# Cross-attention and FP4 feed-forward on one core: x's halves transposed apart, q from two products of fp16 pairs

## The chip, the cores and the metric

One Trainium2 chip, of which the kernel uses 1 core. The metric is the device time of one execution in microseconds: 1689.21 us, the median of 3 runs (1687.62 to 1690.19).

## The reference

x is (4, 2048, 512), the context (4, 77, 512), weights 512x512 for attention and 1408x512 for the feed-forward part, all float32.

```python
x = x + attention(layernorm(x), ctx, ctx, mask, Wq, bq, Wk, bk, Wv, bv, Wo, bo)   # 16 heads of 32, 77 keys
x = x + ffn(layernorm(x))
# ffn: h = silu(fp4(x) @ fp4(w_gate).T) * (fp4(x) @ fp4(w_up).T);  out = fp4(h) @ fp4(w_down).T
# fp4: blocks of 16 along the last dimension, scale = max|block| / 6, each value snapped to the E2M1 grid, times scale
```

Nothing is rounded but by fp4. The kernel therefore works with pairs of 16-bit numbers (a high part and the rest) wherever TensorE multiplies.

## The kernel before, in words

The 8192 rows of x are 64 tiles of 128 rows. A tile passes through six steps in order: first norm (tile m), queries, scores and softmax (n), weighted values (b), output projection, residual, second norm and quantization (a), gate and up products with silu (f), quantization of h (d), down product and result (e). In one iteration of the main loop each step works on another tile, so that seven tiles are in flight: e, d, f, a, b, n, m are s-2 to s+4. The loop (`tiles`, with a `step` function for each engine) makes 60 iterations; `step` of the DMA queue SP counts from n instead, with the same meaning of the letters. What runs before it (weights quantized, transposed and split; tiles 0 to 3 on their way) and after it is written out by hand.

The order of work on each engine is written out, and semaphores join the engines. Nothing is reordered at run time: an engine that waits holds all that stands behind it in its `step`.

- **VectorE, step at L1688.** first_norm(m) opens the iteration; then h's quantization (`top`, `scale_h`, `row_top`, `row_inverse`, `divide` on 128x1408), `q_low`, the low half of the normed x (`half_low(xn_h)`), the two `maximum` of the scores, `residual` and second norm of tile a, `h_chunk(f, 0)`, `snap` and `rescale_h`, `probabilities_low(n, 0)`, `tile_out(e)`, x's quantization (`top(xj)` ... `rescale(xj)`), `probabilities_low(n, 1)`, and last the low halves of o, x and h between the other `h_chunk`s.
- **ScalarE, step at L1224.** `q_high`, `masked`, `normed` and `normed_high` (m), `h_codes(d)`, which waits for `divide(hj)`, `silu_chunk(f, 0)`, 16 exponentials with the copy `probabilities_high(n, 0)` after the 12th, a second copy `probabilities_again(n, 0)`, `normed_second(a)`, for which `top(xj)` on VectorE waits, and the rest. Exponential and silu need different function tables, so two table loads stand in each iteration.
- **TensorE, step at L910.** `queries(n)`, `clear_scores`, gate and up chunk 0, `scores(n)`, `projection(a)`, `down(e)`, chunk 1, `weighted_values(b)`, chunks 2 and 3. A query group is one matmul with the bias and 4 x 3 products of bf16 pairs (high*high, high*low, low*high).
- **SP.** All transfers of the loop, among them the transposing DMAs that bring the normed x (128x2x512), o, the quantized x, the probabilities (two pairs) and h (128x2x1408) from row to column layout, each one instruction for both halves. The order is load_x1(e), load_x(m+1), the normed x, mask, store_x1(a), load_residual(a+1), store_out(e), probabilities pair 0, quantized x (L441), o, h, probabilities pair 1. A transfer whose semaphore is not there holds the ones behind it.
- **GpSimd.** residual plus bias, both rsqrt of the norms, and scales of h.

x1_new holds the residual of one tile: `residual(a)` waits until the preceding tile's `store_x1` has landed. Gate and up chunk 0 of tile f needs that tile's quantized x transposed, and all four `h_chunk` of the preceding tile done, since chunks share PSUM banks.

In the part ahead of the loop, TensorE transposes 512x512 weights, ScalarE copies the high halves out of PSUM and VectorE computes the low ones (`fills`); between them ScalarE squares and sums w_down, w_gate and w_up (`scan`, 12 pieces), from which a power of two scales w_down (DOWN) and w_gate and w_up (GATE_UP). k and v go to DRAM and return for each batch.

## Time and profile before

| | |
|---|---|
| median of 3 runs | 1689.21 us |
| the profiled execution | 1687.9 us, of which its span is 1686.1 us |
| TensorE matmuls | 1458.9 us busy, 87% |
| VectorE | 1488.0 us busy, 88% |
| ScalarE | 1263.8 us busy, 75% |
| GpSimd | 393.8 us busy, 23% |
| DMA | 272.71 MB in 718018 packets |
| mean granted TensorE clock | 0.966 of full speed |

Busy times are of one profiled execution. A matmul's and an instruction's duration overlaps its follower's start by some tens of nanoseconds, so the distance between two starts ("pitch") is what an instruction costs its engine. Times in rows are microseconds from the span's start unless marked ns; L777 is line 777 of the kernel. "idle before <-" is time in which the engine stood still ahead of an instruction and what ended it.

### The profile page before, as it was taken

The page shows a single profiled execution, that of the slowest core. Times are in us where ns is not written, and L with a number is a line of the kernel's source. Part 1 is how long each engine was busy: PE and PEld are TensorE (multiplying, and loading weights), DVE is VectorE, ACT ScalarE, POOL GpSimd, SP SyncE. Part 2 cuts the span into 40 slices and gives each one's busy share as a digit, 9 for nine tenths or more (in the row PEclk, how much of TensorE's full clock was granted, in tenths as well). Part 3 has the DMA queues.
Part 4 walks back from the last instruction along what each step waited for, and adds up shares of the span by engine and source line. Part 5 has one row for each costly group of instructions (what it writes and reads, how often), then busy time and mean ns, then how long its engine had stood idle before and what let it go on. Part 6 is the DMA issues. An engine that isn't in the chain of part 4 may idle for free.

```text
span 1686.1 us, 43867 instructions
## 1 busy us (share of the span) xinstructions
PE 1458.9 (87%) x15235; PEld 936.0 (56%) x15300; DVE 1488.0 (88%) x2436; ACT 1263.8 (75%) x2415; POOL 393.8 (23%) x635
## 2 busy tenths in 40 slices
PE   3655799999999999999999999999999999999686
PEld 3343455665556555566555666556665566655443
DVE  5799699999999999999999999999999999999775
ACT  4666677788777887778877788777787777887531
POOL 5232222222222222222222122221212212122120
PEclk7876899999999999999999999999999999999999
DMA  7545687777786777777777767787777777677624
GB/s 250 198 127 121 120 167 167 160 162 176 165 179 160 162 173 172 168 158 160 174 178 172 157 160 167 173 173 156 166 169 177 173 159 161 161 178 163 141 74 95
DMA packets 718018, 272.71 MB, mean 162 GB/s; under 512 B 667578, under 2 KB 669526, under 8 KB 717982
## 3 DMA queue, kind: packets, MB, share of 16 engines
q1 hardware_dynamic: 716814, 272.06, 70.3%
q10 hardware_dynamic: 1168, 0.20, 0.1%
q8 instruction: 19, 0.31, 0.1%
q14 instruction: 17, 0.14, 0.0%
HBM read 73.75 MB, written 34.86 MB: 64 GB/s over the span
## 4 chain that ended last, share of the span: by engine, by line
DVE 37%; ACT 33%; issue 18%; DMA 4%; PE 3%; another core or an unknown queue 1%; DVEq 1%; ACTq 1%; SPq 1%; POOL 0%; POOLq 0%
ACT probs L1147 12%; DVE h_room L1495 7%; DVE h_sc L1459 6%; ACT h_room L1213 5%; ACT p_h L1170 5%; ACT L1147 5%; DVE h_room L1648 4%; ACT silu_g L1141 3%; DVE h_sc L1491 3%; ACT q_room L1205 3%; DVE x_sc L1459 3%; DVE q_room L1628 3%; DVE ln_stats L1612 2%; PE psum L777 2%
## 5 line engine op out<-in xcount | busy, mean ns | idle before, releaser
L851 PE MATMUL psum<-wguT,t_room 128*128 128x352 f16 x4096 | 647.5, 314 | 94.5 <-DMA t_room<-halves 78.5
L851 PEld LDWEIGHTS psum<-wguT,t_room 128*128 128x128 f16 x4096 | 392.5, 98 | 318.5 <-issue 86.7
L777 PE MATMUL psum<-wdT,ph_room 128*128 128x512 f16 x1408 | 317.6, 382 | 8.5 <-DMA ph_room<-h_room 4.3
L1147 ACT ACTIVATE probs<-psum,neg_max 128x77 f32<-128x77 f32 x1024 | 234.8, 350 | 4.9 <-DVE neg_max L1654 4.2
L777 PEld LDWEIGHTS psum<-wdT,ph_room 128*128 128x128 f16 x1408 | 138.3, 98 | 177.4 <-issue 9.4
L686 POOL TENSOR_TENSOR io_room<-io_room,bo_all 128x512 f32<-128x512 f32 x64 | 82.6, 1290 | 595.9 <-DVE h_room L1648 568.7
L777 PE MATMUL psum<-t_room,wqT 128*128 128x128 bf16 x3072 | 198.4, 221 | 0.0
L777 PEld LDWEIGHTS psum<-t_room,wqT 128*128 128x128 bf16 x3072 | 187.8, 99 | 3.0
L777 PE MATMUL psum<-woT,t_room 128*128 128x512 bf16 x704 | 166.5, 386 | 12.2 <-issue 10.1
L1141 ACT ACTIVATE silu_g<-psum,w_back 128x352 f32<-128x352 f32 x256 | 139.7, 546 | 21.6 <-PE psum L851 20.7
L1065 ACT ACTIVATE h_code<-h_room 128x1408 f16<-128x1408 bf16 (+2 forms) x94 | 107.6, 1151 | 62.1 <-DVE h_room L1495 62.1
L1187 ACT ACTIVATE io_room<-io_room,ln_shift,ln_rstd 128x512 f32<-128x512 f32 x64 | 52.2, 815 | 128.7 <-POOL ln_shift L676 128.7
L1648 DVE TENSOR_TENSOR h_room<-psum,silu_g 128x352 f32<-128x352 f32 x256 | 132.9, 519 | 12.8 <-ACT silu_g L1141 12.6
L1411 DVE SCALAR_TENSOR_TENSOR h_room<-h_room 128x1408 f16<-128x1408 f16 x64 | 104.0, 1625 | 26.0 <-ACT h_room L1213 26.0
L676 POOL TENSOR_SCALAR ln_shift<-ln_mean_var,ln_rstd 128x1 f32<-128x1 f32 x128 | 117.6, 919 | 12.6
L777 PEld LDWEIGHTS psum<-woT,t_room 128*128 128x128 bf16 x768 | 71.0, 99 | 85.2 <-issue 6.3
L672 POOL TENSOR_TENSOR ln_var_eps<-ln_mean_var,eps 128x1 f32<-128x1 f32 x128 | 25.0, 196 | 395.7 <-DVE ln_mean_var L1678 338.3
L1406 DVE TENSOR_TENSOR p_h<-probs,p_h 128x624 bf16<-128x624 f32 x128 | 103.9, 812 | 15.2 <-ACT p_h L1164 15.1
L1506 DVE TENSOR_TENSOR h_room<-h_code,h_sc 128x1408 f32<-128x1408 f16 x64 | 104.0, 1625 | 6.8 <-DVE h_code L1502 0.5
L1176 ACT CAST t_room<-psum 128x512 bf16<-128x512 f32 x64 | 37.5, 586 | 89.2 <-PE psum L777 89.2
L1495 DVE SCALAR_TENSOR_TENSOR h_room<-h_room,h_sc 128x1408 f32<-128x1408 f32 x64 | 103.2, 1612 | 0.1
L1459 DVE TENSOR_REDUCE h_sc<-h_room 128x88 f32<-128x1408 f32 x64 | 102.6, 1603 | 0.1
(135 smaller groups left out, 2295.8 us busy)
## 6 DMA issues: line engine op xcount, KB each, us to landing
io_room<-in_x_dram SPq DMA_DIRECT2D x128, 256.0 KB, 2.9
x_scratch<-x_new SPq DMA_DIRECT2D x64, 256.0 KB, 2.1
x_cur<-x_scratch SPq DMA_DIRECT2D x64, 256.0 KB, 2.7
out_dram<-io_room SPq DMA_DIRECT2D x64, 256.0 KB, 2.0
t_room<-halves SPq DMA_TRANSPOSE x192, 3.4
raw<-in_L_ffn_w_down_dram SPq DMA_DIRECT2D x4, 704.0 KB, 6.8
raw<-in_L_ffn_w_gate_dram SPq DMA_DIRECT2D x11, 256.0 KB, 2.6
raw<-in_L_ffn_w_up_dram SPq DMA_DIRECT2D x11, 256.0 KB, 2.9
```

The source lines that it names most:

```text
L676: own.did(pool.tensor_scalar(shift, mean_var[:, 0:1], rstd, -1.0, ALU.mult, ALU.mult), done, value)
L777: ins = pe.matmul(dst, left(i), right(j), start=first and n == 0, stop=last and n == len(terms) - 1)
L851: ins = pe.matmul(ps[:, 0:CW], left[:, i, kc, :], wguT[:, which, j, kc, cols], start=(kc == 0 and i == HI), stop=(kc == KC - 1 and i == LO))
L1065: act.activation(dst, truncated(val), ACT.Copy, scale=CODE_SCALE).then_inc(done, 1)
L1141: act.activation(silu_g[:, c % 2, :], gate_ps[c][:, 0:CW], ACT.Silu, scale=w_back[:, GATE_UP:GATE_UP + 1]).then_inc(silu_done, 1)
L1147: ins = act.activation(probs[:, h, 0:KEYS], score_ps[:, r, g, :], ACT.Exp, bias=neg_max[:, h:h + 1])
L1406: return own.did(dve.tensor_tensor(dst, ps, high, ALU.subtract), signal, value)
L1411: return own.did(dve.scalar_tensor_tensor(dst, high, 1.0 - SPLIT, whole, ALU.mult, ALU.add), signal, value)
L1459: step_of(job, dve.tensor_reduce(job.sc[:, 0, 0:job.nb], blocks(job.src), AX_X, ALU.max, apply_absolute_value=True))
L1495: step_of(job, dve.scalar_tensor_tensor(blocks(job.val), blocks(job.src), job.gain * TIES_DOWN, spread(job.sc, 2, job.nb), ALU.mult, ALU.m ...
L1506: step_of(job, dve.tensor_tensor(blocks(job.res), blocks(job.code), spread(job.sc, row, job.nb), ALU.mult), job.done)
L1648: own.did(dve.tensor_tensor(h[:, c * CW:(c + 1) * CW], up_ps[c][:, 0:CW], silu_g[:, c % 2, :], ALU.mult), h_done, f * CHUNKS + (c + 1))
```

## The change

Four things are changed.

1. **Queries.** x's normed halves and Wq's become fp16 pairs whose low part is made so that two products (high*high and low*low, the pairing that gate, up and down already use) give the whole: 8 instead of 12 product matmuls in each of 4 groups. For that Wq is scaled by a power of two of its norm, which adds two squaring passes over the raw Wq, a scaling pass on ScalarE over it (128x2048), a third column in the norm arithmetic, a scaling of the ones row of the bias and a scaling pass on VectorE over all keys (`k_room`, 128x2464), which `k_scratch`'s store now waits for. `half_low(xn_h)` becomes `xn_rest`, one instruction of the same shape.
2. **The quantized x is transposed by halves.** Two transposing DMAs of 4 blocks of 128x128 instead of one of 8. The high one may start when chunk 3's high products of the preceding tile are done (`gu_hi`); each chunk multiplies all high parts first and then all low parts, and chunk 0 waits for the low half between the two.
3. **Orders** of the loop's `step` on ScalarE, VectorE and SP.
4. A constant `minus_ident` is made once on GpSimd and used by nothing.

TensorE's order of steps and GpSimd's loop are as before. The tail is as before but for the split transfer and its waits.

```diff
-        wqT = sb("wqT", [P, 2, KC, D], BF16)
+        wqT = sb("wqT", [P, 2, KC, D], F16)
...
-            sp.wait_ge(prep_lo, KEYS_DONE)
+            sp.wait_ge(k_scaled, 1)
             sp.dma_start(k_scratch..., k_all...).then_inc(kv_stored, 16)
...
-            def xq_transposed(a):
+            def xq_high_transposed(a):
+                after(xq_hi, a + 1)
+                after(gu_hi, a)
+                transposed(xqT[:, HI], xq_h[:, HI], xqh_loaded)
+
+            def xq_low_transposed(a):
                 after(xq_lo, a + 1)
                 after(gu_ps, a * CHUNKS)
-                transposed(xqT..., xq_h..., xqT_loaded)
+                transposed(xqT[:, LO], xq_h[:, LO], xqT_loaded)
... (SP, one iteration, new order)
                 if e is not None:
                     load_x1(e)
+                if a is not None and existing(a + 1) is not None:
+                    load_residual(a + 1)
                 ... keys and mask as before ...
+                if m is not None:
+                    normed_transposed(m)
+                if m is not None and existing(m + 1) is not None:
+                    load_x(m + 1)
+                if a is not None:
+                    xq_high_transposed(a)
+                if a is not None:
+                    xq_low_transposed(a)
+                if b is not None:
+                    o_transposed(b)
+                if d is not None:
+                    h_transposed(d)
                 if a is not None:
                     store_x1(a)
                 ... values as before ...
                 if n is not None:
                     probabilities(n, 0)
                     probabilities(n, 1)
+                if e is not None:
+                    store_out(e)
...
             def gate_up_chunk(left, c, f=None):
-                for kc in range(KC):
-                    for i, j in PAIRS:
+                for i, j in PAIRS:
+                    if f is not None:
+                        pe.wait_ge(xqh_loaded if i == HI else xqT_loaded, 16 * f + 16)
+                    for kc in range(KC):
...
                         ins = split_product(q_bank[...], lambda s: wqT[...],
-                                            lambda s: xnT[:, s, kc, :], False, kc == KC - 1)
+                                            lambda s: xnT[:, s, kc, :], False, kc == KC - 1, PAIRS)
... (ScalarE, ahead of the loop)
+                        act.activation(attn_raw[2], attn_raw[2], ACT.Identity,
+                                       scale=w_full[:, QUERY:QUERY + 1]).then_inc(wq_scaled, 1)
...
+                    if scan_after[n] == KC - 1:
+                        act.wait_ge(scanned, KC)
+                        scan_queries()
... (ScalarE, one iteration)
                     q_high(n)
                     masked(n)
+                if f is not None:
+                    silu_chunk(f, 0)
                 if m is not None:
                     normed(m)
                     normed_high(m)
                 if d is not None:
                     h_codes(d)
-                if f is not None:
-                    silu_chunk(f, 0)
                 if n is not None:
                     exponentials_first(n)
                     exponentials_second(n, range(2))
-                    probabilities_high(n, 0)
                     exponentials_second(n, range(2, GROUPS))
-                    probabilities_again(n, 0)
                 if a is not None:
                     normed_second(a)
+                if n is not None:
+                    probabilities_high(n, 0)
                 if f is not None:
                     silu_chunk(f, 1)
+                if n is not None:
+                    probabilities_high(n, 1)
                 if a is not None:
                     x_codes(a)
-                if n is not None:
-                    probabilities_high(n, 1)
+                if d is not None:
+                    h_high(d)
                 if b is not None:
                     o_high(b)
                 if f is not None:
                     silu_chunk(f, 2)
                 if a is not None:
                     xq_high(a)
                 if n is not None:
+                    probabilities_again(n, 0)
                     probabilities_again(n, 1)
-                if d is not None:
-                    h_high(d)
                 if f is not None:
                     silu_chunk(f, 3)
... (VectorE, after the keys)
+                if n == KEYS_DONE:
+                    own.after()
+                    own.did(dve.tensor_scalar(k_room, k_room, w_back[:, QUERY:QUERY + 1], None, ALU.mult), k_scaled, 1)
```

VectorE's loop order after, in one line per stretch (what moved is `q_low`, the second `maximum`, `xn_rest`, `probabilities_low(n, 0)`, `h_chunk(f, 1)`, `rescale(xj)`, `tile_out` and `h_chunk(f, 2)`):

```
first_norm(m), top(hj), q_low(n), first_norm_end(m), scale_h, row_top, row_inverse, divide(hj), maximum(n, 0),
residual(a), second_norm(a), second_norm_end(a), maximum(n, 1), h_chunk(f, 0), snap(hj), xn_rest(m), rescale_h,
top(xj), scale(xj), inverse(xj), divide(xj), probabilities_low(n, 0), sums_inverse(b), normalised(b), snap(xj),
h_chunk(f, 1), probabilities_low(n, 1), rescale(xj), tile_out(e), half_low(o_h), half_rest(xq_h), half_rest(h_h),
h_chunk(f, 2), h_chunk(f, 3)
```

## Rows read from the trace of the kernel before

**Rows 1.** Busy time by engine in one loop iteration, windows view; TensorE clock, DMA share.
```profile
core 0: us, PE busy (x) PEld busy (x) DVE busy (x) ACT busy (x) POOL busy (x), PEclk, DMA share, GB/s
821.96:845.30 23.34, 21.58 (x237) 13.83 (x234) 21.56 (x35) 18.78 (x37) 5.33 (x9) 1.00 0.76 169
```

**Rows 2.** Chain that ended last, 790 to 850: start, duration, engine, tile, line.
```profile
825.95 1.62 DVE h_room L1495
...
828.88 0.54 ACT silu_g L1141
...
835.64 0.72 ACT q_room L1205
836.38 0.70 DVE x_sc L1459
```

**Rows 3.** Timeline of ScalarE: start, busy, engine, line, operation, tiles, count, idle.
```profile
825.55 0.81 ACT L1187 ACTIVATE io_room<-io_room,ln_shift,ln_rstd 128x512 f32<-128x512 f32 x1 [2.04 <-POOL ln_shift L676]
...
827.60 1.38 ACT L1065 ACTIVATE h_code<-h_room 128x1408 f16<-128x1408 bf16 x1 [0.51 <-DVE h_room L1495]
828.88 0.54 ACT L1141 ACTIVATE silu_g<-psum,w_back 128x352 f32<-128x352 f32 x1
829.44 1.28 ACT L1147 ACT_TABLE_LOAD   x1
830.73 2.70 ACT L1147 ACTIVATE probs<-psum,neg_max 128x77 f32<-128x77 f32 x12
...
834.92 0.72 ACT L1170 CAST p_h<-probs 128x616 bf16<-128x616 f32 x1
835.51 0.84 ACT L1205 ACTIVATE q_room<-x_new,ln_shift,ln_rstd 128x512 f32<-128x512 f32 x1
```

**Rows 4.** Timeline of VectorE, the same stretch.
```profile
819.98 1.63 DVE L1411 SCALAR_TENSOR_TENSOR h_room<-h_room 128x1408 f16<-128x1408 f16 x1 [0.33 <-ACT h_room L1213]
...
825.41 0.63 DVE L1406 TENSOR_TENSOR t_room<-psum,t_room 128x512 bf16<-128x512 f32 x1
...
828.08 1.50 DVE L1654 TENSOR_REDUCE neg_max<-psum 128x8 f32<-128x616 f32 x2
...
834.20 0.81 DVE L1406 TENSOR_TENSOR p_h<-probs,p_h 128x624 bf16<-128x624 f32 x1 [0.22 <-ACT p_h L1164]
834.93 0.74 DVE L1685 SCALAR_TENSOR_TENSOR io_room<-psum,h_unscale,x_cur 128x512 f32<-128x512 f32 x1
```

**Rows 5.** Timeline of TensorE: two query groups' starts, then chunk 0.
```profile
819.43 0.22 PE L871 MATMUL psum<-ones_b,bq_rows 96*128 96x128 bf16 x1
...
820.16 0.22 PE L871 MATMUL psum<-ones_b,bq_rows 96*128 96x128 bf16 x1
...
823.34 2.56 PE L851 MATMUL psum<-wguT,t_room 128*128 128x352 f16 x16 [1.32 <-DMA t_room<-halves]
```

**Rows 6.** Timeline of the DMA queue SP: start and duration of issues.
```profile
819.88 2.66 SPq L405 DMA_TRANSPOSE t_room<-halves  x2
822.80 2.90 SPq L405 DMA_TRANSPOSE ph_room<-h_room  x1
```

**Rows 7.** DMA issues, 800 to 1000: tiles, count, KB each, us to landing.
```profile
x_scratch<-x_new SPq DMA_DIRECT2D x9, 256.0 KB, 2.1
...
t_room<-halves SPq DMA_TRANSPOSE x25, 3.4
...
ph_room<-h_room SPq DMA_TRANSPOSE x9, 4.5
```

**Rows 8.** The chain ahead of the loop: two pieces.
```profile
44.22 1.47 ACT silu_g L1081 x2
45.70 5.94 DMA h_room<-in_L_ffn_w_up_dram
```

**Rows 9.** Groups of lines: a VectorE pass over 1408 columns of 16 bits.
```profile
L1502 DVE TENSOR_SCALAR h_code<-h_code 128x1408 uint16<-128x1408 uint16 x64 | 34.5, 540 | 1.0 <-ACT h_code L1065 1.0
```

**Rows 10.** The chain behind the loop: the last tile's probabilities, pair 1.
```profile
1595.83 4.28 DMA ph_room<-p_h
```

More of the change, by code:

```diff
@@ L157, in xattn_fp4_ffn_kernel @@
         t_room = sb("t_room", [P, 4, 2, KC, P], BF16)
-        xnT, qT, oT = (t_room[:, n] for n in range(3))
+        xnT = t_room[:, 0].bitcast(F16)
+        qT, oT = (t_room[:, n] for n in range(1, 3))
         xqT = t_room[:, 3].bitcast(F16)
-        xqT_last = xnT.bitcast(F16)
+        xqT_last = xnT
         halves = sb("halves", [P, 3, 2, D], BF16)
-        xn_h, o_h = (halves[:, n] for n in range(2))
+        xn_h = halves[:, 0].bitcast(F16)
+        o_h = halves[:, 1]
         xq_h = halves[:, 2].bitcast(F16)
@@ L616, in _ @@
             own.after()
-            own.did(pool.tensor_copy(ident_b[:], ident[:]), consts_done, 1)
+            own.did(pool.tensor_copy(ident_b[:], ident[:]))
+            own.did(pool.tensor_tensor(minus_ident[:], zeros_b[:], ident[:], ALU.subtract), consts_done, 1)
             own.restart()
@@ L792, in _ @@
                         waited.add(which)
-                        pe.wait_ge(raw_sems[which], 16)
+                        pe.wait_ge(*raw_sems[which])
                     for r in range(KC):
@@ L1080, in scan, with scan_queries @@
                 at_least(act, scanned, n)
+                if n == 4:
+                    act.wait_ge(q_scanned, 2)
                 act.activation(scan_out, scan_room[n], ACT.Square,
                                accum_out=squares[:, n:n + 1]).then_inc(scanned, 1)
+            def scan_queries():
+                act.wait_ge(wq_loaded, 16)
+                whole = attn_raw[2].rearrange("p n k -> p (n k)")
+                half = KC * D // 2
+                for part in range(2):
+                    if part:
+                        act.wait_ge(q_scanned, 1)
+                    act.activation(scan_out[:, 0:half], whole[:, part * half:(part + 1) * half], ACT.Square,
+                                   accum_out=squares[:, len(SCANS) + part:len(SCANS) + part + 1]).then_inc(q_scanned, 1)
             scan_after = {WK - 1: 1, CTX - 1: 2, CTX + 1: 3, KEYS_DONE - 5: 4, KEYS_DONE - 3: 5, KEYS_DONE - 1: 6,
@@ L1439, in weight_unit @@
                 own.after()
-                if kind == DOWN:
-                    own.did(dve.tensor_scalar(w_back[:, one], w_back[:, one], 1.0 / (W_GAIN * gain), None, ALU.mult),
-                            w_scaled, kind + 1)
+                if which == 1:
+                    down, query = slice(DOWN, DOWN + 1), slice(QUERY, QUERY + 1)
+                    own.did(dve.tensor_scalar(q_gain[:], w_unit[:, query], W_GAIN * SPLIT * Q_GAIN, None, ALU.mult))
+                    own.did(dve.tensor_scalar(w_back[:, query], w_back[:, query], 1.0 / (W_GAIN * SPLIT * Q_GAIN), None,
+                                              ALU.mult))
+                    own.did(dve.tensor_scalar(w_back[:, down], w_back[:, down], 1.0 / (W_GAIN * gain), None, ALU.mult),
+                            w_scaled, 1)
+                    own.after()
+                    dve.wait_ge(consts_done, 1)
+                    own.did(dve.tensor_scalar(ones_b[:], ones_b[:], q_gain[0:3 * QUAD], None, ALU.mult), ones_ready, 1)
                 else:
@@ L1582, in _ @@
                 n += 1
+                if n == KEYS_DONE:
+                    own.after()
+                    own.did(dve.tensor_scalar(k_room, k_room, w_back[:, QUERY:QUERY + 1], None, ALU.mult), k_scaled, 1)
             own.restart()
@@ L1696, in step @@
                     top(hj)
+                if n is not None:
+                    q_low(n)
                 if m is not None:
@@ L1715, in step @@
                     second_norm_end(a)
+                if n is not None:
+                    maximum(n, 1)
                 if f is not None:
@@ L1719, in step @@
                     snap(hj)
+                if m is not None:
+                    xn_rest(m)
+                if d is not None:
                     rescale_h(hj, d)
-                if n is not None:
-                    probabilities_low(n, 0)
-                if e is not None:
-                    tile_out(e)
                 if a is not None:
@@ L1729, in step @@
                     divide(xj)
-                if f is not None:
-                    h_chunk(f, 1)
+                if n is not None:
+                    probabilities_low(n, 0)
                 if b is not None:
@@ L1736, in step @@
                     snap(xj)
-                    rescale(xj)
+                if f is not None:
+                    h_chunk(f, 1)
                 if n is not None:
                     probabilities_low(n, 1)
+                if a is not None:
+                    rescale(xj)
+                if e is not None:
+                    tile_out(e)
                 if b is not None:
                     half_low(o_h, o_sb, o_hi, o_lo, b)
-                if f is not None:
-                    h_chunk(f, 2)
                 if a is not None:
@@ L1748, in step @@
                 if f is not None:
+                    h_chunk(f, 2)
                     h_chunk(f, 3)
```

169 lines of the change are left out of this document (86 added, 83 removed).

## The prediction

> **What bounds the kernel now.** I read the page first (busy tenths, clock), then one iteration of the loop in the windows view, then the chain of waits in the same stretch, and last the timelines of ScalarE, VectorE, TensorE and SP. The page shows TensorE at nine tenths nearly throughout, which looks like a kernel bound by TensorE. The iteration from 821.96 to 845.30 says otherwise [rows 1]: it takes 23.34 us, of which TensorE is busy 21.58, VectorE 21.56 and ScalarE 18.78, at full clock. So TensorE and VectorE both have 1.8 us to spare and neither is full. The chain [rows 2] runs in a ring through VectorE and ScalarE alone: VectorE divides h (825.95), ScalarE goes on with silu, exponentials and copies to the second norm (835.64), VectorE takes x's block maxima (836.38), quantizes x, finishes the halves and comes round to the next division of h. No matmul and no transfer lies on it. TensorE's one large wait, 1.32 us ahead of chunk 0 [rows 5], is for the transposed x, which is a product of this ring.
>
> I cut the ring in three, with D0 = 821.96, where VectorE starts first_norm, as zero of the iteration:
> A, from x's maxima to the next D0: 845.30 - 836.38 = 8.92 us [rows 1, 2].
> B, from D0 to the start of ScalarE's h code: 827.60 - 821.96 = 5.64 [rows 1, 3].
> C, from there to x's maxima: 836.38 - 827.60 = 8.78 [rows 2, 3].
> The sum is 23.34, the whole iteration.
>
> **The change, part by part.**
>
> *Queries.* A group's pitch is 820.16 - 819.43 = 0.73 us for 13 matmuls [rows 5], so 0.056 each. 16 fewer per tile are 0.9 us of TensorE, 54 us over 60 iterations. Since TensorE is not on the ring, I give this nothing by itself. It does let TensorE be ready for chunk 0 earlier, which matters only if the quantized x is there.
>
> *C becomes shorter.* silu_chunk(f, 0) moves out from between the h code and the exponentials: 829.44 - 828.88 = 0.56. Two copies of probabilities leave the stretch ahead of the second norm; one has a pitch of 835.51 - 834.92 = 0.59 and the other the same shape [rows 3]. C = 8.78 - 0.56 - 1.18 = 7.04. The number of table loads stays two, so their 1.28 us [rows 3] stays in C. What is late next in C: the second `maximum` now comes after residual and norm, at about D0 + 8.7 us, while the first 8 exponentials end at 5.74 + 1.28 + 1.28 + 8 x 0.225 = 10.1 (2.70 / 12 = 0.225 each, rows 3). It is hidden by 1.4 us. The second norm's statistics have two VectorE instructions less ahead of them (one `maximum` and the low half of the normed x are behind them now), so GpSimd's rsqrt, for which the second norm waits, comes earlier than it did.
>
> *A becomes longer.* VectorE's two instructions that used to be done before x's maxima, probabilities_low(n, 0) and tile_out, are now behind them: 0.73 (834.93 - 834.20) and 0.74 [rows 4]. The wait of 0.33 for ScalarE's high half of h goes, because h_high now comes long before. x's snap now has to wait a little: x_codes follows two copies, a table load of 1.28 and a silu, and comes out about 0.15 us behind VectorE. One semaphore gap of some 0.05 closes, which leaves +0.10. A = 8.92 + 1.47 - 0.33 + 0.10 = 10.16; nearest row for the snap wait is 0.22 for p_h [rows 4], so from 0 to 0.2.
>
> *B.* The same instructions, with q_low (0.63, rows 4) moved ahead. It used to cover the latency between reciprocal and division, which now stands bare: I take +0.1 (0 to 0.15). normed(m) came at D0 + 3.59 [rows 3] after a norm that now ends one q_low (0.54 pitch) later, so normed_high, which ended 0.51 ahead of 827.60 [rows 3], at D0 + 5.13, ends at about 5.67, just ahead of the division's end. B = 5.74.
>
> The new ring is 10.16 + 5.74 + 7.04 = 22.94 us, 0.40 less. The other limits: VectorE is busy 21.56 [rows 1], with the gaps between dependent instructions some 21.9, so it would wait about 1.0 us for x's second norm. TensorE would be busy 21.58 - 0.90 = 20.7.
>
> *The split transpose.* The low half is ready when it was: xq_lo is followed by the same VectorE work up to D0. SP issued the 8-block transfer at 819.88 and chunk 0 began at 823.34, 3.46 later [rows 5, 6], at D0 + 1.38. Now the high pass starts at about D0 + 0.1 (h_chunk 3 frees the banks) and lasts 1.25, so the low half, landing near D0 + 1.2 to 1.3, is just in time. Chunk 0 ends at D0 + 2.7 rather than 3.9, and silu 0 at 3.3, before normed at 4.1: 0.8 us of cover. SP's queue carries one more issue, 2.66 for two of 8 blocks [rows 6], so some 0.1 to 0.2 more; it has gaps. The Trainium skill ("DMA: Bandwidth & Descriptors", Anatomy of one DMA) gives each DMA a fixed cost of about 2.0 us whatever its size, which speaks against splitting. If the low half paid that behind the high one it would land, as an estimate from that page, near D0 + 2.3, and eat 1.0 of 0.8 us of cover: the ring would be 23.1 instead of 22.9. The rows cannot tell it, but 8 blocks take 3.4 and 22 blocks 4.5 [rows 7], so most of it is fixed, and two in flight one behind the other (o behind x, rows 6) do land.
>
> *SP's order.* h's transfer is now ahead of store_x1 and of both pairs of probabilities, which are needed 13 us into the next iteration. h is issued from D0 to 2.95, store_x1 at about 3.2, lands at 5.3 (2.1, rows 7); residual waits for it at 5.65 + 0.75 (half of 1.50, rows 4) = 6.4. Hidden by 1.1, and a VectorE wait there is again covered by the 1.0 us that it waits later.
>
> *Ahead of the loop.* Two squaring passes on ScalarE (about 2.4 us) fall where VectorE lags; 0 to 1, I take 0.2. The scaling of Wq on 2048 columns, 2.0 us by 1.47 for 1408 [rows 8], stands ahead of the w_down and key copies and reaches the chain at scan 6 with about 1.4 us. The pass over the keys, 2464 columns, is 0.95 by 0.54 for 1408 in a fast mode [rows 9] and 2.8 by the division's 1.62 for 1408 [rows 2]; I take 1.5. It holds k_scratch's store and behind it the scan loads on which the chain then waits 5.94 us [rows 8]. Together +3.3 (1.9 to 5). The prologue's queries are off the chain; the split transfers in it cost 0.4.
>
> *Behind the loop.* TensorE waits for the last tile's pair 1, which lands 4.28 us after its issue at 1595.83 [rows 10], 3.9 after the last h_chunk. Now store_x1 and pair 0 stand ahead of it: issue at about D0 + 5.6, +1.6 us.
>
> **Sum.** Span 1686.1 - 60 x 0.40 (24.0) + 3.3 + 0.4 + 1.6 = 1667.4. Around the span lie 1.8 us (1687.9 - 1686.1), so 1669.2; the profiled run was 1.3 under the median, so 1670.
>
> **Rivals.**
>
> *VectorE becomes full.* If the ring is shorter than I make it, VectorE's 21.9 us bound. For it: it is only 1.0 under, and all moved waits are soft. Against: C is made of ScalarE work without a gap. Time: 1687.9 + 5.3 - 60 x 1.44 = 1607 fully, 1635 for half way. Chance 0.12.
>
> *The ring closes elsewhere.* Late low halves of x or normed_high, each by 0.4 us or so, give the reduction back: the iteration stays at 23.2 to 23.35, time 1686 to 1694. For it: low half and chunk 0 have 0.1 us of play, normed_high 0.07. Against: 0.8 us of cover behind chunk 0. Chance 0.12, half of it within 0.2% of before.
>
> *x1's store is late, and the kernel slower.* It now stands behind h's 22 blocks. The point from which it decides: 1.0 us of VectorE's cover and 0.40 of gain are used up when it lands after D0 + 7.8, 4.6 us after its issue. Nearest rows: 2.1 and 4.5 [rows 7], and 5.94 for a load behind a store [rows 8]. At 5.2 (lands 8.4, residual 2.0 late) the iteration is 22.94 + 1.0 = 23.9, time 1730. Against: the queue's issue, not the transfer, is the longer part of h's. Chance 0.10. The Trainium skill (same page, Queues, rings and completion order) says that a DMA's semaphore lands only after every earlier write of the same DMA engine; by that the store could signal no sooner than h has landed, D0 + 4.5 [rows 7], and not before about 6.6 if its own 2.1 came behind that: 0.2 late, still covered.
>
> *The change doesn't relieve the ring,* because ScalarE is held by a wait inside it that I don't see (mask, scores): to 1680. Chance 0.08, of which 0.06 are still faster by more than 0.2%.
>
> **Chances.** Mine, 1650 to 1682: 0.58. Faster by over 0.2% is 0.58 + 0.12 + 0.06 + 0.06 = 0.82, within 0.2% (3.4 us, about what a measurement of this kernel can tell) 0.06 + 0.01, slower 0.10 + 0.01. The range for 8 in 10, 1625 to 1692, takes in half-way relief to VectorE's bound and the ring that closes elsewhere.
>
> **What would show it.** The windows view of a loop iteration should read about 22.9 us, TensorE busy 20.7, VectorE 21.5. VectorE's x_sc should wait for ScalarE's second norm near 1.0 us, the exponentials run 16 in one piece, and TensorE's wait for t_room ahead of chunk 0 be under 0.3 (a second one inside it would show the low half late). residual with no wait for a DMA shows the store in time. The first loop iteration should begin some 3.7 us later. I am wrong if the iteration is over 23.2 or under 22.3, or if TensorE or a DMA is on the chain.

## The result, and the profile after

The changed kernel takes 1647.65 us (median of 4 runs, 1646.56 to 1649.0) against 1689.32; the ratio is 0.9758 (95% interval 0.9744 to 0.9771), 41.7 us less. I had forecast 1670, 19 us less: the direction was right, the size was less than half of what came. The time lies inside my wide range (1625 to 1692) and 2 us under the narrow one (1650 to 1682). Its profiled execution took 1648.1 us, with a span of 1646.3, which is 39.8 less than that of before.

The windows view of one loop iteration, beside [rows 1] (an iteration runs from one first_norm on VectorE to the next; L1683 is what L1612 was):

```profile
core 0: us, PE busy (x) PEld busy (x) DVE busy (x) ACT busy (x) POOL busy (x), PEclk, DMA share, GB/s
804.98:827.52 22.54, 20.93 (x221) 12.81 (x218) 21.26 (x35) 18.77 (x36) 5.84 (x9) 1.00 0.78 179
```

The iteration went from 23.34 to 22.54 us. Of VectorE's 22.54 us, 21.26 are busy; TensorE has 1.6 us to spare (1.8 before).

The timeline of VectorE over that iteration, the lines of [rows 4] among them (start, duration, engine, line, operation, tiles; the bracket is the idle time ahead and what ended it):

```profile
804.98 0.69 DVE L1683 BATCH_NORM_STATS2 ln_stats<-io_room 128x6 f32<-128x512 f32 x1
...
811.52 0.69 DVE L1741 TENSOR_TENSOR x_new<-psum,io_room 128x512 f32<-128x512 f32 x1
...
817.72 0.69 DVE L1524 TENSOR_REDUCE x_sc<-q_room 128x32 f32<-128x512 f32 x1 [0.87 <-ACT q_room L1242]
...
819.65 0.81 DVE L1445 TENSOR_TENSOR p_h<-probs,p_h 128x624 bf16<-128x624 f32 x1
820.37 0.25 DVE L1695 RECIPROCAL inv_sum<-psum 128x16 f32<-128x16 f32 x1
820.65 0.69 DVE L1699 TENSOR_TENSOR q_room<-psum,inv_sum 128x512 f32<-128x512 f32 x1
821.30 0.29 DVE L1567 TENSOR_SCALAR x_code<-x_code 128x512 uint16<-128x512 uint16 x1
821.51 0.52 DVE L1719 TENSOR_TENSOR h_room<-psum,silu_g 128x352 f32<-128x352 f32 x1
...
823.26 0.75 DVE L1756 SCALAR_TENSOR_TENSOR io_room<-psum,h_unscale,x_cur 128x512 f32<-128x512 f32 x1
823.92 0.69 DVE L1445 TENSOR_TENSOR halves<-q_room,halves 128x512 bf16<-128x512 f32 x1
824.52 0.69 DVE L1456 SCALAR_TENSOR_TENSOR halves<-halves,q_room 128x512 f16<-128x512 f16 x1
825.12 1.62 DVE L1456 SCALAR_TENSOR_TENSOR h_room<-h_room 128x1408 f16<-128x1408 f16 x1
826.66 0.95 DVE L1719 TENSOR_TENSOR h_room<-psum,silu_g 128x352 f32<-128x352 f32 x2
827.52 0.69 DVE L1683 BATCH_NORM_STATS2 ln_stats<-io_room 128x6 f32<-128x512 f32 x1
```

The one wait of VectorE in this iteration is that for x's second norm (817.72). From x's maxima to the next first_norm it runs without a gap: 9.80 us, the part A of the prediction. h's 1.62 us pass starts with no wait, where [rows 4] has one of 0.33.

The timeline of ScalarE ends the two other parts, beside [rows 3]:

```profile
810.74 1.38 ACT L1084 ACTIVATE h_code<-h_room 128x1408 f16<-128x1408 bf16 x1
812.13 1.28 ACT L1184 ACT_TABLE_LOAD   x1
813.43 3.55 ACT L1184 ACTIVATE probs<-psum,neg_max 128x77 f32<-128x77 f32 x16
816.75 0.93 ACT L1242 ACTIVATE q_room<-x_new,ln_shift,ln_rstd 128x512 f32<-128x512 f32 x1
...
820.64 0.63 ACT L1084 ACTIVATE x_code<-q_room 128x512 f16<-128x512 bf16 x1
```

B is 810.74 - 804.98 = 5.76, C is 817.72 - 810.74 = 6.98. The 16 exponentials run in one piece, with neither silu nor a copy between the h code and the norm.

TensorE and SP over the same stretch, two timelines (the first beside [rows 5], the second beside [rows 6]):

```profile
804.77 0.31 PE L903 MATMUL psum<-zeros_b 32*128 32x308 bf16 x4 [0.64 <-DVE h_room L1719]
805.20 2.56 PE L871 MATMUL psum<-wguT,t_room 128*128 128x352 f16 x16
```

```profile
801.83 4.07 SPq L411 DMA_TRANSPOSE t_room<-halves  x3
806.22 2.88 SPq L411 DMA_TRANSPOSE ph_room<-h_room  x1
809.37 0.36 SPq L424 DMA_DIRECT2D x_scratch<-x_new  x1
810.06 4.81 SPq L411 DMA_TRANSPOSE ph_room<-p_h  x2
```

Chunk 0 runs at 0.22 us after first_norm with no wait for a transfer, ahead or inside, where it stood 1.32 us before. SP spends 4.07 us on three transposes (x high, x low, o) where two (x, o) cost 2.66.

**Where the 39.8 us come from** (one profiled execution of each kernel). The loop: from the first to the last of 59 starts of first_norm it was 187.89 to 1545.70, now it is 192.81 to 1503.94, which is 46.7 less (58 iterations by 0.80 are 46.4). Ahead of the loop: 192.81 - 187.89 = 4.9 more. From the last of these starts to the end: 142.4 against 140.4, 2.0 more. -46.7 + 4.9 + 2.0 = -39.8.

### The profile page after: what moved, and what is told of

The parts are those of the page before. It is cut to its first block, busy times and chain, and to the rows that moved or that the text cites. A ratio compares the mean times of both kernels' runs of the same rounds, so it can differ in the third digit from the quotient of the medians.

```text
span 1646.3 us, 42146 instructions
## 1 busy us (share of the span) xinstructions
PE 1422.9 (86%) x14211; PEld 876.7 (53%) x14276; DVE 1472.3 (89%) x2441; ACT 1266.3 (77%) x2420; POOL 423.5 (26%) x636
## 4 chain that ended last, share of the span: by engine, by line
DVE 42%; ACT 25%; issue 16%; DMA 5%; POOL 3%; PE 3%; SPq 3%; DVEq 1%; ACTq 0%; POOLq 0%
ACT probs L1184 11%; DVE p_h L1445 5%; DVE h_sc L1524 5%; ACT L1184 4%; DVE h_room L1719 4%; DVE h_room L1456 3%; ACT io_room L1224 3%; SPq L411 3%; ACT q_room L1242 2%; DVE halves L1456 2%; DVE q_room L1699 2%; DVE x_sc L1524 2%; DVE io_room L1756 2%; DVE ln_stats L1683 2%; DVE q_room L1571 2%
## 5 line engine op out<-in xcount | busy, mean ns | idle before, releaser
L871 PE MATMUL psum<-wguT,t_room 128*128 128x352 f16 x4096 | 659.6, 315 | 48.2 <-DVE h_room L1719 41.0
L871 PEld LDWEIGHTS psum<-wguT,t_room 128*128 128x128 f16 x4096 | 388.5, 98 | 287.7 <-DVE h_room L1719 63.7
L1184 ACT ACTIVATE probs<-psum,neg_max 128x77 f32<-128x77 f32 x1024 | 227.8, 373 | 4.3 <-DVE neg_max L1725 3.6
L717 POOL TENSOR_TENSOR h_unscale<-h_sc,out_back 128x1 f32<-128x1 f32 x64 | 34.1, 534 | 544.6 <-remote 541.3
L796 PE MATMUL psum<-t_room,wqT 128*128 128x128 f16 x2048 | 140.5, 222 | 0.0
L1719 DVE TENSOR_TENSOR h_room<-psum,silu_g 128x352 f32<-128x352 f32 x256 | 127.2, 517 | 14.4 <-ACT silu_g L1178 14.3
L796 PEld LDWEIGHTS psum<-t_room,wqT 128*128 128x128 f16 x2048 | 129.8, 99 | 3.0
L711 POOL TENSOR_SCALAR h_sc<-h_sc 128x88 f32<-128x88 f32 x64 | 104.7, 1636 | 56.1 <-DVE h_sc L1556 49.1
L1560 DVE SCALAR_TENSOR_TENSOR h_room<-h_room,h_sc 128x1408 f32<-128x1408 f32 x64 | 104.0, 1625 | 2.1
L1725 DVE TENSOR_REDUCE neg_max<-psum 128x8 f32<-128x616 f32 x128 | 99.9, 782 | 0.3 <-PE psum L914 0.3
L1201 ACT CAST p_h<-probs 128x616 bf16<-128x616 f32 x128 | 96.8, 756 | 0.7 <-DMA ph_room<-p_h 0.7
```

The source lines that it names most:

```text
L711: own.did(pool.tensor_scalar(h_sc[:, 3, 0:h_top], h_sc[:, 1, 0:h_top], h_sc[:, 2, h_top:h_top + 1], H_GAIN * CODE_GAIN, ALU.mult, ALU.mult ...
L796: ins = pe.matmul(dst, left(i), right(j), start=first and n == 0, stop=last and n == len(terms) - 1)
L871: ins = pe.matmul(ps[:, 0:CW], left[:, i, kc, :], wguT[:, which, j, kc, cols], start=(kc == 0 and i == HI), stop=(kc == KC - 1 and i == LO))
L1184: ins = act.activation(probs[:, h, 0:KEYS], score_ps[:, r, g, :], ACT.Exp, bias=neg_max[:, h:h + 1])
L1560: step_of(job, dve.scalar_tensor_tensor(blocks(job.val), blocks(job.src), job.gain * TIES_DOWN, spread(job.sc, 2, job.nb), ALU.mult, ALU.m ...
L1719: own.did(dve.tensor_tensor(h[:, c * CW:(c + 1) * CW], up_ps[c][:, 0:CW], silu_g[:, c % 2, :], ALU.mult), h_done, f * CHUNKS + (c + 1))
```

## The experiments

Two theories. *Orders:* the whole gain is the ring through VectorE and ScalarE, cut by the new orders; the two products and the split transpose give nothing by themselves. *TensorE:* it stands still less ahead of chunk 0 and has 16 matmuls fewer, and part of the gain, the part that I missed, is that. Six kernels tell them apart and take the change to pieces; five more test the reading by making the ring shorter.

### The two products, undone

```diff
-  lambda s: xnT[:, s, kc, :], False, kc == KC - 1, PAIRS)
+  lambda s: xnT[:, s, kc, :], False, kc == KC - 1)
```

> The changed kernel, but each query group again multiplies three products (12 matmuls on the new fp16 pairs, so q is not the reference's). Theory: the loop is set by a ring of VectorE and ScalarE (A from x's maxima to first_norm, B to the h code, C to x's maxima), TensorE has room. TensorE gets 0.9 us more an iteration; it waits 0.64 us for h_chunk 2 ahead of clear_scores now, and silu 0 has 0.74 us of cover, so the iteration stays at 22.54 to 22.65 us and the time at 1648 to 1655. Rival (fewer matmuls carry the gain): 22.54 + 0.9 = 23.4 an iteration, about 1700.

1647.84 us (1647.6 to 1647.98), ratio 0.9752. The windows view of its iteration:

```profile
804.98:827.52 22.54, 21.59 (x233) 13.54 (x231) 21.26 (x35) 18.49 (x36) 5.84 (x9) 1.00 0.77 179
```

TensorE is busy 0.66 us longer and the iteration is the same to the hundredth. The saving on TensorE is worth nothing here. (q of this kernel isn't the reference's, since the low halves are made for two products; the work is what is compared.)

### The orders, undone

The `step` functions of ScalarE, VectorE and SP are those of before (with the two transfers of the quantized x one behind the other in the old place); the products, the split and all work ahead of the loop are the changed kernel's.

> The changed kernel with the loop orders of ScalarE, VectorE and SP as before; two products, scaled Wq and split transpose stay. Theory: the ring is that of before, 23.3 to 23.4 us an iteration, and with the dearer part ahead of the loop (4.9 us) the time is 1690 to 1696. Rival (products and split carry the gain): at most 22.9 an iteration, 1665 or less.

1692.06 us (1690.09 to 1694.97), ratio 1.0018 (1.0008 to 1.0027), iteration 23.36. Without the new orders nothing of the gain is left, and the rest of the change costs 2.5 us net. The 16 matmuls fewer give nothing under the new orders, and under the old ones they and the split together give nothing. It does not yet say that the orders suffice alone; that is the next kernel.

### The split transpose, undone

```diff
-  transposed(xqT[:, HI], xq_h[:, HI], xqh_loaded)
+  sp.sem_inc(xqh_loaded, 16)
...
-  transposed(xqT[:, LO], xq_h[:, LO], xqT_loaded)
+  transposed(xqT (both halves), xq_h (both halves), xqT_loaded)
```

> The changed kernel, but the quantized x is transposed in one DMA after its low half, as before. Theory: chunk 0 starts at D0 + 1.4 instead of D0 + 0.22, silu 0 ends at D0 + 4.65, and normed, ready at 4.18, comes 0.47 later, and with it the h code (B 5.76 becomes 6.2): iteration 23.0 us, time about 1676. Rival (split hidden, or it costs SP as much as it gives): 22.5 an iteration, 1645 to 1650.

1683.83 us, but from 1679.67 to 1697.33 in 10 runs; ratio 0.9983 (0.9957 to 1.0009). Neither side of the expectation came: the time is over 1676, but most iterations are at 22.7, well under 23.0. Two neighbouring iterations of it, windows view, and TensorE's timeline across them:

```profile
773.20:795.87 22.67, 20.71 (x221) 12.87 (x218) 21.29 (x36) 18.56 (x36) 5.84 (x9) 1.00 0.75 171
795.87:820.17 24.30, 22.35 (x221) 13.49 (x218) 21.35 (x36) 18.55 (x36) 5.83 (x9) 0.93 0.71 160
```

```profile
774.50 2.56 PE L871 MATMUL psum<-wguT,t_room 128*128 128x352 f16 x16 [1.20 <-DMA t_room<-halves]
...
795.65 0.31 PE L903 MATMUL psum<-zeros_b 32*128 32x308 bf16 x4 [0.60 <-DVE h_room L1719]
797.15 4.22 PE L871 MATMUL psum<-wguT,t_room 128*128 128x352 f16 x16 [1.19 <-DMA t_room<-halves]
...
821.46 2.56 PE L871 MATMUL psum<-wguT,t_room 128*128 128x352 f16 x16 [1.19 <-DMA t_room<-halves]
```

The waits are the same each time, 0.60 and 1.19. What differs is chunk 0: 4.22 us instead of 2.56 in the middle one. From 797.15 to 799.25 the granted clock reads 0.50, the lower of TensorE's two levels (1.2 GHz), and from 802.10 it is 1.00 again. 17 of 58 iterations are of this kind (23.9 to 24.5 us), one near the loop's start is 26.19 (a wait of 2.48, and the chunk behind it takes 4.85), and the other 40 (the first, 25.72 by 25.70, left aside, at 22.55 to 22.78) are 0.10 above the changed kernel's on the average. Over the 58 iterations the loop is 36.0 us longer: 27 us from the 17 beyond that 0.10, 3.5 from the one, 6 from 0.10 in each. (The span is 34.3 longer; the loop starts 3.3 earlier here, and what follows it is 1.6 longer.) So the split is worth little by what it moves, some 6 us, and some 30 where TensorE's clock stays up with it. In the changed kernel TensorE has only the first of the two waits, and from 214 to 1560 us none of its chunks runs at half rate. The ten times of this kernel follow its mean granted clock: 0.942 to 0.944 in the four of 1679.67 to 1680.59, 0.933 to 0.936 in the four of 1691.68 to 1697.33.

So neither half of the change gives the gain alone. The new orders without the split are 6 us under the kernel before, the split without the new orders 2.5 above it, both together 42 under. The theory of orders was wrong to give the split nothing, and the theory of TensorE was right in one half: TensorE's matmuls are not the limit, but how long it stands ahead of chunk 0 is worth time, by its clock.

### Each engine's order alone, undone

In each of three kernels one engine's `step` is that of before and all else the changed kernel's.

> The changed kernel with ScalarE's loop order as before, VectorE's and SP's as changed. Theory (ring): C is again 8.7 us (silu 0 and two copies back in it), A keeps tile_out and probabilities_low: 9.8 + 0.4 (h's high half late again) + 5.7 + 8.7 = 24.6 us an iteration, time 1750 to 1780, slower than before. Rival (each order brings its share of the gain): between 22.6 and 23.3 us, 1650 to 1690.

> The changed kernel with VectorE's loop order as before, ScalarE's and SP's as changed. Theory (ring): probabilities_low(n, 0) stands ahead of x's maxima and waits for a copy that ScalarE now makes after the second norm, so C is 6.98 + 0.75 + 0.72 + 0.66 = 9.1, A 8.5, B 5.7: 23.3 us, time 1688 to 1700. Rival (ScalarE's order alone carries the gain): 22.5 us, 1650.

> The changed kernel with SP's loop order as before, ScalarE's and VectorE's as changed. Theory: probabilities pair 0, for which ScalarE's second copy is now made last, stands ahead of the quantized x in the queue and holds it for 2 us and more, so chunk 0 comes some 2.5 us late, silu 0, normed and the h code with it: 24 to 25 us an iteration, 1730 to 1790, with TensorE's clock falling in some iterations. Rival (the queue has room): 22.5 to 22.7 us, 1650 to 1655.

| kernel | median us | ratio (interval) | iteration us |
|---|---|---|---|
| ScalarE's order old | 1806.78 | 1.0700 (1.0682 to 1.0718) | 25.23 |
| VectorE's order old | 1719.80 | 1.0195 (1.0177 to 1.0214) | 23.51, some longer |
| SP's order old | 1787.19 | 1.0588 (1.0570 to 1.0606) | 24.0 to 25.6, a few 26.1 to 28.4 |
| all three old | 1692.06 | 1.0018 (1.0008 to 1.0027) | 23.36 |

Each alone is slower than all three together, and slower than before. The orders are one edit, not three. Two of the three expectations were too low: 24.6 us for ScalarE's old order, 23.3 for VectorE's. What stands in the ring, one timeline row of each, of VectorE, VectorE and TensorE:

```profile
815.22 0.69 DVE L1523 TENSOR_REDUCE x_sc<-q_room 128x32 f32<-128x512 f32 x1 [2.75 <-ACT q_room L1242]
```

```profile
801.53 0.81 DVE L1445 TENSOR_TENSOR p_h<-probs,p_h 128x624 bf16<-128x624 f32 x1 [1.61 <-ACT p_h L1201]
```

```profile
817.75 4.17 PE L869 MATMUL psum<-wguT,t_room 128*128 128x352 f16 x16 [2.28 <-DMA t_room<-halves]
```

With ScalarE's old order C is 8.78 again (815.22 - 806.44, where its h code starts), the term of [rows 2, 3], while VectorE keeps its two instructions behind x's maxima: the cost of the change without its gain. Its VectorE then also waits 0.84 for h's high half, and TensorE 2.06 ahead of a chunk, which takes 4.24 (in about half of the iterations; in the others the same wait leaves the chunk at full rate). With VectorE's old order probabilities_low stands ahead of x's maxima and waits for a copy that ScalarE now makes behind the second norm; the ring goes through that copy. With SP's old order a pair of probabilities, which may start only when its low half is there, stands ahead of x's halves, and chunk 0 waits 2.28 us and runs at half rate.

### tile_out ahead of x's maxima

VectorE waits 0.87 us ahead of x's maxima, and `tile_out` with a pitch of 0.66 stands behind them, in A. Moved into that wait it should shorten the ring by its pitch. `h_chunk(f, 2)` goes between the low halves of o and x, so that the latter does not wait for its high half.

```diff
   rescale_h(hj, d)
+  if e is not None:
+      tile_out(e)
   if a is not None: top(xj) ...
...
-  if e is not None:
-      tile_out(e)
   half_low(o_h, o_sb, o_hi, o_lo, b)
+  h_chunk(f, 2)
   half_rest(xq_h, xq, xq_hi, xq_lo, a)
```

> The changed kernel with two VectorE moves: tile_out(e) between rescale_h and x's maxima, where VectorE waits 0.87 us for the second norm, and h_chunk(f, 2) between the low halves of o and x, so that x's does not wait for ScalarE. Theory (the ring): A becomes 9.80 - 0.66 = 9.14, B and C stay, iteration 21.9 us, time 1607 to 1613; VectorE's wait at x's maxima shrinks to 0.2. Rival (another limit is near: TensorE, the x1 store that residual waits for, or the quantized x which is now ready 0.43 us later before D0): the iteration stays over 22.2, time over 1627.

1783.01 us, ratio 1.0557 (1.0539 to 1.0574), where 1607 to 1613 was expected and the rival said over 1627. Waits between 300 and 1400 us (engine, tile and line, what ended them, total, times, longest), and two rows of its timelines:

```profile
DVE io_room L1756 <- DMA x_cur<-x_scratch: 102.2, 45, 5.1
...
805.46 4.24 PE L871 MATMUL psum<-wguT,t_room 128*128 128x352 f16 x16 [2.08 <-DVE h_room L1719]
...
822.83 0.36 SPq L416 DMA_DIRECT2D x_cur<-x_scratch  x1
```

tile_out needs the residual of its tile from DRAM, and SP issues that load only 12 us into the iteration, behind x1's store and the result's. The instruction was ready to go earlier, its operand was not, and this time too TensorE's wait (2.08) is followed by a chunk at half rate (4.24 us).

### The same, with SP's order fitted to it

```diff
   def step(n, j, ...):          # SP
-      load_x1(e)                # first of the step
...
+      store_x1(a)
+      store_out(e)
+      load_x1(d)
       xq_high_transposed(a)
       xq_low_transposed(a)
       o_transposed(b)
       h_transposed(d)
-      store_x1(a)
...
-      store_out(e)              # last of the step
```

> As the kernel with tile_out early, and SP's transfers moved with it: store_x1(a), store_out(e) and the load of x1 for the next tile's tile_out stand ahead of the quantized x's transfers, where SP has a gap. Theory: tile_out early was slow only because it waited for x_cur, which SP issues some 11 us into the iteration behind the probabilities, and because TensorE's waits then let its clock fall. With x_cur there, A is 9.14, B 5.76, C 6.98: iteration 21.9 us, time about 1608, no clock below 1.00 in the loop. Rival (TensorE or the quantized x is the next limit): over 22.2 us, over 1627, with half-rate chunks again.

1610.55 us (1608.76 to 1611.81), ratio 0.9536 (0.952 to 0.9552), 37 us less than the changed kernel; expected was 1608. Windows view and VectorE's timeline:

```profile
790.98:812.88 21.90, 21.05 (x221) 12.69 (x218) 21.27 (x35) 18.68 (x37) 5.48 (x9) 1.00 0.82 185
```

```profile
802.88 0.74 DVE L1756 SCALAR_TENSOR_TENSOR io_room<-psum,h_unscale,x_cur 128x512 f32<-128x512 f32 x1
803.73 0.69 DVE L1524 TENSOR_REDUCE x_sc<-q_room 128x32 f32<-128x512 f32 x1
...
812.88 0.69 DVE L1683 BATCH_NORM_STATS2 ln_stats<-io_room 128x6 f32<-128x512 f32 x1
```

A is 812.88 - 803.73 = 9.15, by 0.65 less than 9.80; B (5.76) and C (6.99) stay. The sum of the three is 21.90. It was expected at 21.88 from the changed kernel's terms with tile_out's pitch, 0.66, taken out of A. Two iterations near the loop's start are longer, 25.41 and 22.70: in the first of them TensorE waits 2.75 for h's transfer, and the 22 matmuls behind that wait take 6.61 us instead of 4.91. They are 4.3 us of the time.

> SP's order of early_out_and_loads (x1's store, the result's store and x1's load ahead of the quantized x) on the changed kernel, VectorE as in the changed kernel. My theory (the ring through VectorE and ScalarE sets the iteration, and the wait of residual for x1's store, 0.26 us in 31 of 49 iterations, stands in VectorE's cover of 0.7 to 0.9 us at x's second norm): the iteration stays at 22.54 us, that wait goes and the one at the second norm grows by as much; only the tail, without its load of x1, gives up to 0.9 us: 1646.5 to 1648 us. Rival: the queue's order is what makes early_out_and_loads fast, since the store lands inside the ring: iteration 22.3 or less, under 1634 us. A second rival: three transfers more ahead of the quantized x make its transposed halves late, and the iteration is over 22.7: above 1657 us.

1653.01 us (1650.61 to 1655.08), ratio 0.9788: an expectation missed by some 5 us. The iteration is 22.54 as expected and the wait for x1's store is gone, but three iterations are 25.76, 23.82 and 23.49 us long, where the changed kernel has 22.54, 22.54 and 22.62. The result's store now stands ahead of x's halves and waits for tile_out at the end of VectorE's iteration, so x's halves are issued 1.96 us ahead of first_norm instead of 3.14 and TensorE waits some 0.8 for them. That hides in the steady iteration, and no chunk there falls to half rate. In the longest of the three TensorE then waits 2.39 for h's transfer, and its mean granted clock is 0.93; in the third, where a batch begins, it waits 1.18 for the probabilities behind the loads of the values. SP's order and VectorE's belong together here too.

> early_out_and_loads without the move of h_chunk(f, 2): tile_out ahead of x's maxima and SP's early stores and load stay. The ring loses tile_out's pitch of 0.66 us from A (9.80 to 9.14) in both. With h_chunk(f, 2) no longer between the low halves of o and x, the low half of x needs ScalarE's sixth of the quantized high half sooner; my theory is that it waits there by about 0.3 us, inside A: iteration 21.9 + 0.3 = 22.2 us, 1626 to 1630 us. Rival: the wait is already covered (ScalarE is ahead): 21.90 us and 1610 us.

1626.61 us (1626.03 to 1628.15), ratio 0.9627, iteration 22.20, as expected: without the move of h_chunk(f, 2) the low half of x waits 0.2 for its high half, inside A, and 0.3 us of the 0.64 are lost.

> early_out_and_loads with one more edit, in SP's last step alone: h's transfer stands behind both pairs of probabilities instead of ahead of them. The iteration stays at 21.90 us. In the tail TensorE's wait for the last tile's probabilities is 14.55 us in the changed kernel and was 11.41 before; my theory is that h's transfer (2.9 us of the queue) ahead of them is what lengthens it, and nothing waits for h there: 3 to 3.5 us less than early_out_and_loads, 1606.5 to 1608 us. Rival: down's wait for h takes its place in the tail and nothing is gained: 1610 to 1611 us.

1607.26 us (1604.11 to 1608.88), ratio 0.9513 (0.95 to 0.9526). The tail's wait of TensorE in it:

```profile
1517.66 1.07 PE L888 MATMUL psum<-v_cur,ph_room 117*128 117x33 bf16 x32 [10.99 <-DMA ph_room<-p_h]
```

10.99 us, where the kernel without this edit has 13.82 and the changed one 14.55. From the last first_norm to the end it takes 137.0 us against 139.8, and the medians are 3.3 apart (the intervals of the two ratios just touch). The profiled executions differ by 7.4: besides the 2.9 of the tail 3.1 lie in the loop's first four iterations, which this edit does not reach. This kernel beats both: 82 us under before and 40 under the changed one.

## Why the prediction was half right

**Bound: right.** VectorE and ScalarE in a ring set the iteration. TensorE's 0.9 us were given nothing, and the kernel with 12 matmuls per group takes the same 22.54. VectorE did not become full, the rival that would have given more: it is busy 21.26 of the 22.54 and waits 0.87.

**C (7.04 forecast, 6.98 measured) and B (5.74, 5.76): right**, to 0.06. The exponentials, the table load and the norm came as [rows 3] had them.

**A (10.16 forecast, 9.80 measured): the step that failed.** The mechanism was right and its size wrong: what I added to A was 0.36 us per iteration too much, so that the ring was forecast to give 0.40 and gave 0.80. I took 8.92 + 1.47 - 0.33 + 0.10. Rows of the kernel before, from the timeline of VectorE:

```profile
839.03 0.69 DVE L1628 TENSOR_TENSOR q_room<-psum,inv_sum 128x512 f32<-128x512 f32 x1
839.64 0.28 DVE L1502 TENSOR_SCALAR x_code<-x_code 128x512 uint16<-128x512 uint16 x1
839.96 0.69 DVE L1506 TENSOR_TENSOR q_room<-x_code,x_sc 128x512 f32<-128x512 f16 x1
...
842.32 0.68 DVE L1411 SCALAR_TENSOR_TENSOR halves<-halves,q_room 128x512 f16<-128x512 f16 x1
843.33 1.63 DVE L1411 SCALAR_TENSOR_TENSOR h_room<-h_room 128x1408 f16<-128x1408 f16 x1 [0.33 <-ACT h_room L1213]
```

By the two timelines, in pitches:

| term | forecast | measured |
|---|---|---|
| probabilities_low and tile_out behind x's maxima | +1.47 | +1.38 (0.72 + 0.66) |
| wait for h's high half goes | -0.33 | -0.41 (pitch 1.01 before, 0.60 now) |
| x's snap | +0.10 | -0.07 (snap 0.32 to 0.21, `normalised(b)` ahead of it 0.61 to 0.65) |
| the rest | 0 | -0.02 |
| sum | +1.24 | +0.88 |

All four lean the same way. For tile_out I put its duration, 0.74, into a sum of pitches: its follower starts 0.66 after it. For the wait I took the bracket, 0.33, and not what it adds between two starts: 842.32 to 843.33 is 1.01, and the same pass without a wait has a pitch of 0.60. The largest of the errors is the snap: I let it wait for ScalarE's x code, and the code (820.64 + 0.63) ends just as VectorE comes to it (821.30). The gain that the mechanism gives is the small difference of two large terms, 1.68 less in C and A's 0.88 more: an error of 0.36 us in 23 is an error of 90% in 0.40, and 58 iterations make 21 us of it.

**TensorE ready for chunk 0: right in kind.** The wait for the transposed x went; I had 'under 0.3', and it is none. The low half was in time: SP began to issue the halves 3.14 us ahead of the next first_norm (824.38 by 827.52), and chunk 0, which starts 0.22 behind first_norm (I had 0.1) and ends at 2.78 (2.7), does not wait for the low half, which I had landing at 1.2 to 1.3. TensorE is busy 20.93 us of the iteration (20.7 forecast), VectorE 21.26 (21.5). But I took the split for a matter of 0.8 us of cover, and what it guards is above all the clock: some 30 us in the kernel without it. I didn't see that term. It is no part of the 21 us that I missed, since in both kernels that I compared every chunk of the loop runs at full rate from 214 us on.

**SP's split cost (+0.1 to 0.2 us per iteration of its queue): wrong.** A third transpose of 4 blocks costs SP a further 1.2 to 1.4 us (4.07 by 2.66), as much as one of 8 blocks. x1's store is therefore issued at D0 + 4.39 rather than 3.2, and residual does wait for it:

```profile
DVE x_sc L1524 <- ACT q_room L1242: 37.3, 48, 1.0
...
DVE x_new L1741 <- DMA x_scratch<-x_new: 8.2, 31, 0.6
```

(waits of the changed kernel, 300 to 1400 us: total, times, longest.) 0.26 us in 31 of 49 iterations; it shortens the 0.8 us wait at the second norm by as much and costs nothing. The rival of the late store had the right place and a price far too high: it lands at D0 + 6.6, not after 7.8.

The Trainium skill's fixed cost of a DMA ("DMA: Bandwidth & Descriptors", Anatomy of one DMA), which I weighed against the split, is fitted there to transfers that GpSimd issues, and here SP issues them. The low half did not land near D0 + 2.3, as I had worked out from it: chunk 0 comes to it near D0 + 1.5 and does not wait. What each half costs by itself this does not measure. By the Trainium skill's order of completions (same page, Queues, rings and completion order) x1's store could not signal before D0 + 6.6, and residual's wait ends at D0 + 6.6 to 6.9 (7.0 once); but the store's issue at D0 + 4.39 and its median of 2.2 us to landing give the same time, so no run here separates them.

**Ahead of the loop (+3.7 forecast): about right.** The pass over the keys took 0.86 us, under my lower end of 0.95, the scaling of Wq the 2.00 that I gave it. The profiled execution of the changed kernel is 4.9 us later at the loop's first start (192.81). But the ten kernels here whose code ahead of the loop is the changed kernel's, itself among them, reach it at 189.9 to 193.0, the middle at 192.0: 2.0 to 5.1 later than the one profile of before, and 4.1 in the middle. The same 11 matmuls behind one transposing DMA take 3.76 to 4.92 us in them and 4.28 before, so what lies between 3.7 and 4.9 is within that scatter and needs no term of its own.

**Behind the loop (+1.6 forecast, +2.0 measured): right in kind, and by luck close.** TensorE's wait for the last probabilities grew from 11.41 to 14.55 us, 3.1 by my 1.6. Of SP's timeline around that wait, before and then after (its last line is from the chain that ended last), and of TensorE's after:

```profile
1589.79 2.66 SPq L405 DMA_TRANSPOSE t_room<-halves  x2
1592.63 2.95 SPq L405 DMA_TRANSPOSE ph_room<-h_room  x1
```

```profile
1545.15 3.98 SPq L411 DMA_TRANSPOSE t_room<-halves  x3
1549.32 2.98 SPq L411 DMA_TRANSPOSE ph_room<-h_room  x1
1552.41 0.51 SPq L424 DMA_DIRECT2D x_scratch<-x_new  x1
1553.17 4.58 SPq L411 DMA_TRANSPOSE ph_room<-p_h  x2
...
1555.60 4.42 DMA ph_room<-p_h
```

```profile
1560.16 1.07 PE L884 MATMUL psum<-v_cur,ph_room 117*128 117x33 bf16 x32 [14.55 <-DMA ph_room<-p_h]
```

From the first transpose to the issue of pair 1 it is 6.04 us before (1589.79 to 1595.83, [rows 10]) and 10.45 after (to 1555.60). The 4.4 more are pair 0 (2.43), the third transpose (1.33) and x1's store (0.76), less 0.1 for h. The queue starts 1.4 us earlier against TensorE's last matmul, which leaves 3.1. So the terms that I had too small are the third transpose, as in the loop, and the store and pair 0. h's transfer stood ahead of pair 1 in the kernel before too, so it did not lengthen the wait, as the expectation of the last kernel had it; that kernel only shows that its 2.9 us can be taken out. Of the 3.1, 1.2 are given back elsewhere in the tail.

**The sum.** The forecast span is 21.1 us longer than the measured one (1667.4 by 1646.3). The ring gave 22.7 more than forecast (46.7 by 24.0), and the two ends took 1.2 and 0.4 of it.

## What to carry to other kernels

In a ring of two engines, write every term as the distance between two starts, waits too, and ask how large the forecast difference is against the error of its terms: here it was 0.40 with 0.36 of error, and the range should have been built from that. The error happened to lie on the side of the gain; of the other sign it would have left none. When an order by hand is changed, the orders of all engines and of the queue are one edit: each undone alone made the kernel 30 to 119 us slower than the one before, and an instruction moved into a wait brought nothing until its operand's load was moved with it. Undoing a part of a change shows what it is worth beside the others: the split was worth 36 us with the new orders and nothing without them. Once the ring is cut, its own wait is the next place to look: the instruction moved into it, with its load, gave 37 us more than the change did.

## What the hardware showed that I had not expected

A wait of TensorE can cost more than itself. Two waits of 0.60 and 1.19 us, one close behind the other, were followed in some iterations by a chunk at the lower of the two clock levels, 4.22 us for 2.56, and waits of 2.06 to 2.28 us were so in three other kernels (4.24, 4.24, 4.17). The same pair of waits left the neighbouring iterations at full clock, and in the kernel with tile_out early so did waits of 2.50 and up to 2.93. The times of unsplit_xq scatter by 1%, with their mean granted clock, and those of the changed kernel by 0.15%. In the kernel before, TensorE waits 1.17 to 1.86 us ahead of chunk 0 in every iteration from 210 to 1560 us, as in [rows 5], and in queue_moves_only some 0.5 and 0.8 close together, and the chunk runs at full rate every time. What decides between the two levels stays open.

A transposing DMA of 4 blocks of 128x128 holds SP's queue 1.2 us, as one of 8 blocks does; one of 22 holds it 2.9. Halving one doubles its cost to the queue.
